# A masked dense layer with its product in Strassen's form, weights brought transposed

**Trace summary.** How to read it: one execution, slowest core, us unless ns; L and a number is a source line. 1 busy time by engine, 2 the same in 40 slices (tenths; PEclk the granted TensorE clock), 3 DMA queues, 4 the chain that set the end, 5 groups by cost and what they waited for, 6 DMA issues and landing times.

```text
span 246.3 us, 3757 instructions
## 1 busy us (share of the span) xinstructions
PE 238.1 (97%) x1376; PEld 207.9 (84%) x1376; DVE 136.4 (55%) x209; ACT 46.6 (19%) x66; POOL 39.9 (16%) x27
## 2 busy tenths in 40 slices
PE   8797999999999999999999999999999999999993
PEld 7676999999888887898888889888888988888893
DVE  3783999999633217995444435444453543444443
ACT  2464555555212010101101010100101010000000
POOL 4043333333811200300030030003003000000000
PEclk9999999999999999999999999999999999999998
DMA  5787878740300001665331423222131413111112
GB/s 176 224 267 271 267 269 267 267 175 0 128 0 3 0 0 43 205 181 170 128 130 43 135 78 128 69 104 93 77 128 55 158 44 128 43 43 43 43 57 72
DMA packets 13530, 29.00 MB, mean 118 GB/s; under 512 B 3888, under 2 KB 4944, under 8 KB 13520
## 3 DMA queue, kind: packets, MB, share of 16 engines
q1 hardware_dynamic: 13376, 28.59, 34.4%
q0 software_dynamic: 144, 0.28, 0.4%
HBM read 20.47 MB, written 8.39 MB: 117 GB/s over the span
## 4 chain that ended last, share of the span: by engine, by line
PE 90%; SPq 4%; DMA 3%; issue 1%; DVE 1%
PE ps_big L571 67%; PE ps_big L484 9%; PE ps_score_t L497 6%; PE ps_score L571 5%; PE ps_turn L476 3%; DMA w_raw<-ffn_w_dram 3%; SPq L159 2%; DMA subj_i<-subjects_dram 1%; SPq L155 1%; SPq L148 1%; PE ps_score L506 1%; SPq L168 0%; PE ps_score_t L595 0%; PE ps_turn L603 0%; DVE ps_score L421 0%
## 5 line engine op out<-in xcount | busy, mean ns | idle before, releaser
L571 PE MATMUL ps_big<-wt_hi,y_hi 128*128 128x512 f32 (+1 forms) x256 | 96.6, 377 | 0.0
L571 PE MATMUL ps_big<-wt_lo,y_hi 128*128 128x512 f32 (+1 forms) x256 | 96.3, 376 | 0.0
L571 PE MATMUL ps_big<-wt_hi,y_lo 128*128 128x512 f32 (+1 forms) x256 | 96.2, 376 | 0.0
L212 POOL TENSOR_TENSOR y_lo<-y_all,y_hi 128x1024 fp32r<-128x1024 f32 x14 | 33.5, 2391 | 149.3 <-ACT y_hi L259 149.3
L571 PEld LDWEIGHTS ps_big<-wt_hi,y_hi 128*128 128x128 f32 x256 | 48.2, 188 | 9.0 <-issue 0.4
L571 PEld LDWEIGHTS ps_big<-wt_hi,y_lo 128*128 128x128 f32 x256 | 48.2, 188 | 8.9
L571 PEld LDWEIGHTS ps_big<-wt_lo,y_hi 128*128 128x128 f32 x256 | 48.2, 188 | 8.7
L412 DVE TENSOR_TENSOR ps_big<-ps_big,cond_bias 128x512 f32<-128x512 f32 (+1 forms) x24 | 16.0, 666 | 65.2 <-PE ps_big L571 65.2
L259 ACT ACTIVATE y_hi<-y_all 128x1024 fp32r (+1 forms) x28 | 29.6, 1057 | 111.2 <-PE ps_big L571 78.6
L484 PE MATMUL ps_big<-mix_w,x_sb 128*128 (+1 forms) x256 | 31.8, 277 | 1.7 <-issue 1.5
L484 PEld LDWEIGHTS ps_big<-mix_w,x_sb 128*128 128x128 f32 x256 | 30.0, 192 | 2.9 <-issue 2.0
(11 more groups left out here) (58 smaller groups left out, 136.0 us busy)
## 6 DMA issues: line engine op xcount, KB each, us to landing
x_sb<-x_dram SPq DMA_DIRECT2D x27, 512.0 KB, 4.1
out_dram<-x_sb SPq DMA_DIRECT2D x28, 256.0 KB, 2.0
w_raw<-ffn_w_dram SPq DMA_DIRECT2D x8, 512.0 KB, 3.6
out_dram<-x_sb SPq DMA_DIRECT2D x8, 128.0 KB, 1.9
x_sb<-x_dram SPq DMA_DIRECT2D x2, 256.0 KB, 3.6
mix_w<-cond_w_dram SPq DMA_DIRECT2D x32, 16.0 KB, 2.8
cond_bias<-ffn_b_dram SPq DMA_DIRECT2D x1, 512.0 KB, 4.1
y_all<-centroids_dram POOLq DMA_DIRECT2D x1, 256.0 KB, 3.9
```

The lines of the kernel that those rows point to most:

```text
L212: eng.tensor_tensor(y_lo[:, :, k, :], y_all[:, bass.ds(i, 1), :, :].rearrange("p a c r -> p (a c) r"), y_hi[:, :, k, :].bitcast(F32), ALU. ...
L571: mm = pe.matmul(product_banks[bank][:, at:at + columns], y[:, c, k, :], w[:, c, first:first + columns], start=(c == 0 and m == 0), stop=( ...
```

**Timings so far.**

- time, median of 3: 247.56 us
- the profiled execution, its own time: 248.15 us
- its span: 246.3 us
- TensorE (PE) busy: 238.1 us, 97%
- VectorE (DVE) busy: 136.4 us, 55%
- ScalarE (ACT) busy: 46.6 us, 19%
- GpSimd (POOL) busy: 39.9 us, 16%
- granted TensorE clock, mean: 0.996
- chain of waits: PE 90%, SyncE's queue 4%, DMA 3%
- DMA: 29.00 MB, mean 118 GB/s

**Computes.**

```python
y = einsum('bct,bcd->bdt', x, cond_w[subjects]) + cond_b[subjects]      # 2048 x 1024
hits = softmax(y @ centroids.T / 0.1) > 0.01                            # 64 clusters
query_sel = any(hits, axis=1); row_sel = any(hits, axis=0)[assignments]
out = x + where(query_sel[:, None] & row_sel[None, :], y @ ffn_w.T + ffn_b, 0)
```

**Patch.** The 16 row tiles are taken as 8 pairs. With the tiles of a pair as the rows and the halves of the contraction as the columns of a 2x2 matrix A of blocks (128 x 512), and the weights as a 2x2 matrix B of blocks (512 x 512), each pair's product is seven block products (the Winograd form) in place of eight. Sums on the left (S1 to S4) are made by GpSimd in place in y_all, those on the right (T1 to T4) by VectorE once. The weights and centroids come transposed from the host, so TensorE's transposes of them are gone. x is loaded straight into y_all, and y is written over it. The second copy of x is added block by block, the stores are 128 x 512.

```diff
+LEFT = {"P1": "A11", "P2": "A12", "P6": "S2", "P5": "S1", "P7": "S3", "P4": "A22", "P3": "S4"}
+RIGHT = {"P1": "B11", "P2": "B21", "P6": "T2", "P5": "T1", "P7": "T3", "P4": "T4", "P3": "B22"}
+PAIR_ORDER = [6, 7, 0, 1, 2, 3, 4, 5]
+PRODUCTS = [("P1", 6), ("P2", 6), ("P1", 7), ("P2", 7)]
+PRODUCTS += [(p, s) for p in ("P6", "P5", "P7", "P4", "P3") for s in (6, 7)]
+PRODUCTS += [("P1", 0), ("P2", 0), ("P6", 0), ("P5", 0), ("P7", 0)]
+for _s in (1, 2, 3, 4):
+    PRODUCTS += [("P1", _s), ("P4", _s - 1), ("P3", _s - 1), ("P2", _s), ("P6", _s), ("P5", _s), ("P7", _s)]
...
 @block.sync
+            for i in range(1, TILES):
+                if i == TILES - 1:
+                    sp.wait_ge(cent_split, 1)
+                load_x(i)
+                load_mix_w(i)
+                # after tiles 3, 5, 8, 11: load_w("B11"), ("B12"), ("B21"), ("B22")
...
 @block.gpsimd
+            def lower_left(product):
+                pool.wait_ge(left_hi, SPLIT_AT[product] + 1)
+                hi, lo = left_parts(product)
+                pool.tensor_tensor(lo, left_source(product), hi.bitcast(F32), ALU.subtract).then_inc(left_lo, 1)
+            def combine(s):
...
+                pool.tensor_tensor(s1, a21, a22, ALU.add).then_inc(s_made["S1"], 1)
+                pool.tensor_tensor(a21, a11, a21, ALU.subtract).then_inc(s_made["S3"], 1)
+                pool.tensor_tensor(a11, s1, a11, ALU.subtract).then_inc(s_made["S2"], 1)
+                pool.tensor_tensor(a12, a12, a11, ALU.subtract).then_inc(s_made["S4"], 1)
...
+            for product in SPLITS[1:]:
+                if product[0] == "P6" and product[1] < 6:
+                    combine(product[1])
+                lower_left(product)
 @block.scalar
+            def upper_left(product):
...
+                if FREED_BY[product] >= 0:     # one of four half-tile cells for y_hi, y_lo
+                    act.wait_ge(product_done, FREED_BY[product] + 1)
+                act.activation(left_parts(product)[0], left_source(product), ACT.Copy).then_inc(left_hi, 1)
 @block.vector
+            for i in range(4, TILES, 2):
+                n = i // 2 - 2
+                add_cond_bias(i)
+                centre(n)
+                add_cond_bias(i + 1)
...
+                if i == 8:   # split_w("B11", 0), split_w("B11", 1)
+                if i == 10:  # diff_w("T1", "B12", "B11", 0), (..., 1)
+                if i == 12:  # split_w("B21", 0), split_w("B21", 1)
+                find_hits(n)
+                lower(dve, i + 1, y_lo_odd)
+                if i == 14:  # diff_w("T2", "B22", "T1", 0), (..., 1)
...
+            diff_w("T4", "B21", "T2", 0)
+            diff_w("T4", "B21", "T2", 1)
+            dve.wait_ge(ffn_b_loaded, 16)
+            dve.wait_ge(mixed, TILES)
+            take_e1(6)
...
+            centre(6)
+            diff_w("T3", "B22", "B12", 0)
+            find_hits(6)
+            diff_w("T3", "B22", "B12", 1)
+            centre(7)
+            split_w("T2", 0)
+            find_hits(7)
+            split_w("T2", 1)
...
+            for s in (1, 2, 3, 4):
+                take_e1(s)
+                finish_c22(s - 1)
+                finish_c21(s - 1)
+                finish_c12(s - 1)
+                sum_c11(s)
+                finish_c11(s)
+                take_ev(s)
+                take_w5(s)
+                take_eu(s)
+                sum_c22(s)
 @block.tensor
+            def product(p, s, bank, columns=slice(0, BANK)):
+                (a_hi, a_lo), b_hi, b_lo = left_parts((p, s)), w_hi[RIGHT[p]], w_lo[RIGHT[p]]
+                for c in range(HC):
+                    for m, (a, b) in enumerate(((a_hi, b_hi), (a_hi, b_lo), (a_lo, b_hi))):
+                        mm = pe.matmul(bank[:, columns], a[:, c, :], b[:, c, columns],
+                                       start=(c == 0 and m == 0), stop=(c == HC - 1 and m == 2))
...
+            score(6)
+            whole_product("P1", 6)
+            turn_scores(6)
+            score(7)
+            whole_product("P2", 6)
+            turn_scores(7)
+            whole_product("P1", 7)
+            pe.wait_ge(hits_ready, PAIRS)
...
+            for p, s in PRODUCTS[4:-1]:
+                whole_product(p, s)
-            def turn_weights(j, n):
-                for q in range(2):
-                    for c in range(QC):
-                        mm = pe.transpose(ps_turn[:, q, c * P:(c + 1) * P],
-                                          w_raw[:, n, (QC * q + c) * P:(QC * q + c + 1) * P], ident[:, :])
-                    mm.then_inc(w_turned, 1)
 def kernel(...):
-        "cond_b": L0_cond_biases, "ffn_w": L0_ffn_weight, "ffn_b": _np.asarray(L0_ffn_bias).reshape(1, -1),
+        "cond_b": L0_cond_biases, "ffn_w": _np.asarray(L0_ffn_weight).T, "ffn_b": _np.asarray(L0_ffn_bias).reshape(1, -1),
```

More of the change, by code:

```diff
@@ new lines @@
+PRODUCTS += [("P1", 5), ("P2", 5), ("P4", 4), ("P6", 5), ("P3", 4), ("P7", 5), ("P5", 5), ("P4", 5), ("P3", 5)]
+AT = {product: n for n, product in enumerate(PRODUCTS)}
+FROM_SCORES = {("P1", 6): (0, 0, 0), ("P2", 6): (0, 0, 1), ("P4", 6): (0, 1, 1), ("P1", 7): (1, 0, 0), ("P2", 7): (1, 0, 1)}
+CELL_OF, _until = {}, {(0, 0): AT["P1", 6], (0, 1): AT["P2", 6], (1, 0): -1, (1, 1): AT["P4", 6]}
+FREED_BY = {}
+for _n, _product in enumerate(PRODUCTS):
+    if _product in FROM_SCORES:
+        CELL_OF[_product] = FROM_SCORES[_product]
+    else:
+        _cell = min(_until, key=_until.get)
+        CELL_OF[_product], FREED_BY[_product] = (0, *_cell), _until[_cell]
+        _until[_cell] = _n
@@ L40, in adaln_ffn_kernel @@
     S, _, D = cond_w.shape
-    O, _ = ffn_w.shape
-    K, _ = centroids.shape
+    _, O = ffn_w.shape
+    _, FC, K = centroids.shape
     R = B * D
@@ L45, in adaln_ffn_kernel @@
     PER = P // C
[L46 to L49, removed]
     PAIRS = TILES // 2
[L51 to L60, removed]
+    HC = FC // 2
+    assert C == D and PER * C == P and 2 * K == P and 2 * S == K and R == 2 * O and O == 2 * BANK and FC * P == T
+    assert PAIRS == len(PAIR_ORDER) and len(PRODUCTS) == 7 * PAIRS
     x_rows = x.rearrange("b c t -> (b c) t")
@@ L67, in sb, with under @@
             return ctx.enter_context(nc.sbuf_tensor(name, shape, dt))
+        def under(*parts):
+            with ExitStack() as own:
+                return [own.enter_context(nc.sbuf_tensor(*part)) for part in parts]
         def sem(name):
             return ctx.enter_context(nc.semaphore(name))
[L73 to L76, removed]
+        block_of_w = [P, HC, BANK]
@@ new lines, in home, with rows_of @@
+        def home(block, s):
+            if (block, s) == ("C12", PAIR_ORDER[1]):
+                return flat(s1_keep[:, 1, :, :])
+            return {"C11": late[:, 2, :], "C12": late[:, 3, :],
+                    "C22": flat(y_half(2 * s + 1, 1)), "C21": flat(y_half(2 * s, 1))}[block]
+        def rows_of(block, s):
+            first = (2 * s + (block[1] == "2")) * P
+            column = (block[2] == "2") * BANK
+            return slice(first, first + P), slice(column, column + BANK)
+        banks = [ctx.enter_context(nc.psum_tensor(f"bank{n}", [P, BANK], F32)) for n in range(6)]
@@ L169, in _ @@
[L169 to L180, removed]
@@ L195, in _ @@
[L195 to L205, removed]
@@ L206, in _ @@
[L206 to L213, removed]
+            load_mix_w(0)
+            sp.dma_start(x_tile(0)[:, T // 2:T], x_rows[0:P, T // 2:T]).then_inc(x_loaded[0], 16)
@@ new lines, in load_c21, with store @@
+            def load_c21(s):
+                split_of(("P3", s))
+                load_again("C21", s)
+            def store(b, s):
+                rows, columns = rows_of(b, s)
+                sp.wait_ge(added, ADDED_AT[b, s])
+                sp.dma_start(out_rows[rows, columns], home(b, s)).then_inc(stored[b], 16)
+            load_c11(6)
+            load_c12(6)
+            load_c22(6)
+            store("C11", 6)
+            load_c11(7)
+            store("C11", 7)
+            load_c22(7)
@@ new lines, in _ @@
+            load_c21(6)
+            load_c21(7)
+            store("C22", 6)
+            store("C21", 6)
+            store("C22", 7)
+            load_c12(7)
+            store("C21", 7)
+            store("C12", 6)
+            store("C12", 7)
+            load_c11(0)
+            store("C11", 0)
+            for s in (1, 2, 3, 4):
+                load_c22(s - 1)
+                load_c21(s - 1)
+                load_c12(s - 1)
+                load_c11(s)
+                store("C22", s - 1)
+                store("C21", s - 1)
+                store("C12", s - 1)
+                store("C11", s)
@@ new lines, in _ @@
+            load_c22(4)
+            load_c11(5)
+            load_c21(4)
+            load_c12(4)
+            store("C22", 4)
+            store("C11", 5)
+            store("C21", 4)
+            store("C12", 4)
+            load_c22(5)
+            load_c21(5)
+            load_c12(5)
+            store("C22", 5)
+            store("C21", 5)
```

(166 more changed lines are left out.)

624 lines of the change are left out of this document (353 added, 271 removed).

**After the run.** The kernel now needs 3.2% more time.

The kernel with the change takes 255.71 us (median of 4 runs, 255.35 to 261.35) where the one before, run beside it, takes 247.36 us: a ratio of 1.032 (95% interval 1.028 to 1.037), so slower by about 8 us.

The account below looks back on a forecast made before the run. TensorE was taken to bound the kernel almost throughout: last first-stage tile near 56 us, 159 us of TensorE work, a tail of about 4 and 3 to 5 for the hits' wait give 223 to 225; predicted 225 us, range 217 to 236.

Parts of the forecast that it names:

- Fewer matmuls save 21.9 us at 228 ns: On TensorE, 56 products of 12 matmuls, 672 in place of 768; the 96 fewer at 228 ns save 21.9 us.
- The transposes' TensorE time: On TensorE, eight rounds of weight transposes, 0.87 us each, and the centroids' go: 7.5 us more saved.
- In the steady part GpSimd and VectorE keep up: Per pair of row tiles in the steady part: TensorE 19.2 us, VectorE 11.5 us, GpSimd 13.2 us.
- The last tile of the first stage is mixed near 56 us: First stage: VectorE about 5.2 us per pair, 2.4 more for four pairs; last tile near 56 us, before 61.
- tile 4 was put at 20 us: First stage: the sum of VectorE's work per pair starts from tile 4, at 20 us.
- The turnover costs 3 to 5 us: Behind the first stage, the counting of hits waits for VectorE behind six weight operations, priced at 3 to 5 us.
- The strongest way to a slower kernel: Steady part: GpSimd's sums and splits at 2.1 us per half-tile operation, 23.5 us a pair, about 250 us; slower 0.04.
- The old tail of about 4 us: At the kernel's end, behind TensorE's work, the tail stays as before, about 4 us.

**Why the prediction was wrong.**

The forecast was 225 us, faster with a chance of 0.94, and the kernel took 255.7 us, 3.2% slower than before. The main cause: up to the point where the products run unbroken (119 us), VectorE sets the pace and not TensorE, by the order of its queue and by its work, and it was given weight work in a form that collides with GpSimd's operations. With the softmax done one pair of tiles later the kernel took 250.9 us; with VectorE's weight work cut to 8 of 512 columns on top, 232.2 us; with all of that work kept, but GpSimd's subtractions of the first stage and most of its first sums cut to 8 columns, 235.6 us.

- *Fewer matmuls save 21.9 us at 228 ns.* Right. The work of 672 with 512 columns is issued for that of 768 (the last product runs as 24 of half the width), and 540 of them run in one unbroken stretch of 122.69 us, 227 ns each. The transposes' TensorE time is gone too.
- *In the steady part GpSimd and VectorE keep up.* Right. From 120 to 240 us TensorE is busy in all 20 of every 20 us, VectorE in 14 to 18.6, GpSimd in 14 to 16. The sizes were low: the forecast's 11.5 us of VectorE and 13.2 of GpSimd per 19.2 us are 12.0 and 13.8 in 20. A GpSimd half-tile split took 1.355 us and not the 1.2 assumed, its sums there 1.35 to 1.62, and VectorE's sums of two SBUF operands about 1.5 us for 0.70. None of this reached TensorE.
- *The last tile of the first stage is mixed near 56 us, with VectorE's queue summed at its durations alone.* This step failed, in two ways. The last mix ended at 69.8 us, 13.8 later. First, the sum took the engines as running freely, while VectorE's bias addition for an odd tile stood behind a softmax reduction whose input TensorE makes one pair later. TensorE was idle for 2.08 us five times, 10.4 us in all, and behind two of these gaps its granted clock was low (0.53 from 49 to 51 us, close to the lower of its two levels of 1.2 and 2.4 GHz, and 0.67 from 58.5 to 61 us), so that a tile's mix of 1.79 us took 3.45 and 2.90. Moving the softmax one pair later took the gaps away and gave 4.9 us of the 255.7. Second, with the gaps gone VectorE was the bound, and its operations had not the lengths of the trace before. There, its weight subtractions read PSUM and SBUF (0.68 us for 128 x 512, also beside a GpSimd subtraction). Transposed weights arrive in SBUF, so now both operands are there, and such an operation waits out the GpSimd operation that runs: with the softmax one pair later two splits took 4.27 us for 2.35, the hits 1.62 for 0.29. A smaller part was neither: tile 4 was put at 20 us and began at 21.3, behind 3.1 us of waiting for x, and tiles 4 and 5 took 5.4 us of mixing for 3.6, at a granted clock of 0.64 from 21.3 to 26 us. No run changed the loads.
- *The turnover costs 3 to 5 us.* The same step failed again. From the last mix to the unbroken run TensorE spent 49.4 us on about 32 us of work (9 products of 2.7, three rounds of scores of 1.9, where the sum had two, and the small ones), and was idle for 13.4 of them. VectorE had six differences and four splits of weights to do before the products P6 and P5, three of them at 2.25 us beside GpSimd's sums, and the softmax that the masks wait for stood behind them. Putting the softmax first, and the splits of T2 late, did not help (258.9 us): the waits moved to the split weights.
- *The strongest way to a slower kernel is GpSimd's chain in the steady part.* The wrong place, and the wrong way: GpSimd did slow the kernel, through VectorE, in the part before, where both its sums and VectorE's operations took 2.1 to 2.3 us. The whole estimate of VectorE and GpSimd was made from rows in which the two hardly ran two-operand SBUF work at once.
- *The old tail of about 4 us.* It was 6.0 us: VectorE's last operation ends 3.6 us behind the last matmul (251.1 and 247.5 us), where it was 1.4 us, since several finishes queue up after the last products.

The trace's collisions agree with the Trainium skill, "SBUF — State Buffer", section "Who interferes with whom": it says that a VectorE instruction with two SBUF inputs contends with a GpSimd instruction that reads SBUF, and that one with at most one SBUF input, outside the two-port modes, does not. By it, the weight subtraction would cost its own length while its source is in PSUM, and up to a whole GpSimd operation more once the source is in SBUF. Both were measured here: 0.68 us for 128 x 512 beside a GpSimd subtraction with the source in PSUM, and 4.27 us for two of 128 x 1024, for 2.35, with it in SBUF. The block goes both ways: a GpSimd sum of 8 columns took 1.06 us beside VectorE's differences of 1.16 us and 0.20 us without them.

What stays open: how the 15.3 us of GpSimd's small work divide between collisions and the shorter chain of sums at the turnover; how the 18.7 us of VectorE's small weight work divide between its own length and the collisions; what of the 7 us between 232.2 and the forecast's 225 the loads cost, for which TensorE still waited 4.8 us there; and whether the order at the turnover matters once the softmax is a pair later (251.3 us with both, the runs from 247.1 to 256.7).

**What to carry to other kernels.**

Saving work on the busiest engine pays only in stretches where that engine is still the bound after the change: sum the other engines per stage with the new work in it, and follow each queue's order to see what an operation stands behind. When an operand moves from PSUM to SBUF, or work is handed to GpSimd beside VectorE, price VectorE's two-operand operations with GpSimd's length added where the two can meet. An experiment that cuts one engine's work to a few columns and keeps every wait tells quickly which engine bounds a stage.

**What the runs showed of the hardware.**

- VectorE and GpSimd take turns in whole operations when VectorE reads two operands from SBUF. VectorE's differences of 128 x 1024 took 2.25 us each beside GpSimd's sums and 1.16 beside sums of 8 columns, and GpSimd's sums of 128 x 512 took 2.15 us beside these differences and 1.28 without. VectorE's additions and subtractions with one operand in PSUM (1.28 us for two of 128 x 512) and its reductions (0.28 us) kept their lengths beside GpSimd.
- A gap labelled "issue" of the same 2.08 us each time was a wait for a semaphore after all: it vanished when the order of another engine's queue was changed. Equal lengths hint at a fixed chain (here a turn, two reductions, an addition) and are not by themselves a sign of instruction supply.
- Behind some idle times the granted clock was lower. After the 5.6 us of idleness at 84 us it was 0.50 from 90 to 93 us, the lower of TensorE's two levels (1.2 GHz in place of 2.4), and matmuls with 512 columns took 0.63 us for 0.39. Of the gaps of 2.08 us, the one at 38.7 us left the clock at 1.00, and the one at 46.7 us was followed by 0.53 from 49 to 51 us, which made one tile's mix 1.7 us longer.
